# Gathering the first two expert blocks on TensorE in a fused vision block

## What was changed

Blocks 0 and 1 become fixed: the first 128 rows of expert 0 and of expert 1. Their tokens are not read back from HBM: VectorE compares each token's row number with the 256 slots (`onehot`), and TensorE multiplies the normalised rows by this 0/1 matrix, summing over the six tiles in a PSUM bank (`gather`), which gives the transposed blocks directly; most fillers in that stretch are gone. ScalarE copies a doubled upper part of the rows for it (`duplicate`). The table covers only the blocks from 2 on. The gates (reciprocal and product) go from VectorE to GpSimd, as a power and a product, just ahead of each tile's dispatch; the row number is reduced straight to an integer, without the conversion. The low part of expert 5's second weight goes from VectorE to GpSimd behind the last dispatch; rounding and low parts of experts 6 and 7 are spread between the steps of blocks 0 and 1, and all are done before VectorE takes block 2's tokens. The gates and token numbers of blocks 0 and 1 are loaded from HBM (`xgate`), and their outputs are formed after block 2's tokens.

```diff
@@ sync
+            sp.wait_ge(table_ready, 1)
             sp.wait_ge(scattered, 32 * TILES)
-            sp.wait_ge(table_ready, 1)
-            load_block(0)
-            load_block(1)
+            load_block(GB)
+            for g in range(GB):
+                at = 1 + g * CAP
+                sp.dma_start(xgate[:, g, :], xs[at:at + BLK, 0:C_IDX + 2]).then_inc(xg_ld, 16)
+            load_block(GB + 1)
@@ gpsimd
+            def gates(t):
+                n = ROWS[t]
+                pool.wait_ge(gexp_ready, t + 1)
+                nc.gpsimd.tensor_tensor(grec[0:n, t:t + 1], gsum[0:n, t:t + 1], minus[0:n, :], ALU.pow)\
+                    .then_inc(pool_step, 1)
+                pool.wait_ge(pool_step, t + 1)
+                nc.gpsimd.tensor_tensor(pay[0:n, t, C_GATE:C_GATE + 2], gexp[0:n, t, 0:2],
+                                        grec[0:n, t:t + 1].to_broadcast([n, 2]), ALU.mult).then_inc(gated, 1)
             def dispatch(t):
                 n = ROWS[t]
+                gates(t)
+                pool.wait_ge(gated, t + 1)
                 pool.wait_ge(row_ready, t + 1)
...
             for t in range(TILES - 3, TILES):
                 dispatch(t)
+            split_w2(EARLY - 1)
@@ tensor
+            def gather(t):
+                n = ROWS[t]
+                m = GB * BLK
+                if t == 0:
+                    pe.wait_ge(less_ready, TILES)
+                    mm(bank[0][:, 0:2 * m], onesh_sb[:, :], before_sb[:, TOK:TOK + 1].to_broadcast([TOK, 2 * m]),
+                       start=True, stop=False)
+                pe.wait_ge(oneh_ready, t + 1)
+                pe.wait_ge(xdup_ready, t + 1)
+                mm(bank[0][:, 0:m], pay[0:n, t, C_X:C_X + DA], oneh[0:n, t, :], start=False, stop=False)
+                last = mm(bank[0][:, m:2 * m], xdup[0:n, t, :], oneh[0:n, t, :], start=False, stop=(t == TILES - 1))
+                if t == TILES - 1:
+                    last.then_inc(gathered, 1)
...
-            fill(0, 4)
+            attended_t(TILES - 1)
+            gates_t(TILES - 2)
+            ranks(TILES - 3)
+            gather(0)
+            out_project(TILES - 1)
+            logits(TILES - 2)
+            gather(1)
+            gather(2)
+            gates_t(TILES - 1)
             ranks(TILES - 2)
-            fill(0, 4)
-            gates_t(TILES - 1)
-            fill(0, 2)
+            gather(3)
             logits(TILES - 1)
-            fill(0, 4)
             ranks(TILES - 1)
+            gather(4)
+            gather(5)
...
-            fill(3, 12)
-            pe.wait_ge(table_ready, 1)
+            fill(3, FILL_FIRST)
...
-            fill(3, FILL_TABLE)
-            pe.wait_ge(scattered, 32 * TILES)
-            fill(3, FILL_LANDED)
             pe.wait_ge(early_free, 1)
-            block_t(0)
-            fill(3, FILL_FIRST)
-            pe.wait_ge(lo_dve, 7)
-            pe.wait_ge(lo_pool, 9)
-            pe.wait_ge(b1_rows, 64)
+            pe.wait_ge(lo_dve, 2)
+            pe.wait_ge(lo_pool, 2)
+            pe.wait_ge(b1_rows, 32)
             pe.wait_ge(b2_split, 1)
-            expert = expert_of(0)
-            layer1(0, expert)
-            block_t(1)
+            layer1(0, 0)
+            for b in range(GB):
+                hidden_t(b)
+                if b + 1 < GB:
+                    layer1(b + 1, b + 1)
+                else:
+                    block_t(GB)
+                layer2(b, b)
+            pe.wait_ge(table_ready, 1)
+            pe.wait_ge(lo_dve, 4)
+            pe.wait_ge(lo_pool, 10)
+            pe.wait_ge(b1_rest, 32)
+            expert = expert_of(GB)
+            pe.wait_ge(late_low, 2)
+            layer1(GB, expert)
+            block_t(GB + 1)
@@ scalar, behind the loop over the tiles
-            for e in range(EARLY, E):
-                round_w2(e)
-                round_w1(e)
...
             tokens_high(0)
+            round_w2(EARLY)
             gelu(0, (0,))
             tokens_high(1)
             gelu(0, (1,))
+            hidden_high(0)
+            round_w1(EARLY)
+            gelu(1)
+            hidden_high(1)
+            for e in range(EARLY + 1, E):
+                round_w1(e)
+                round_w2(e)
+            tokens_high(2)
+            for b in range(GB):
+                output_cross(b)
+            gelu(GB)
+            tokens_high(GB + 1)
@@ vector
             def rows(t):
-                dve.wait_ge(gexp_ready, t + 1)
-                step(v.reciprocal(grec[0:n, t:t + 1], gsum[0:n, t:t + 1]))
-                v.tensor_scalar(pay[0:n, t, C_GATE:C_GATE + 2], gexp[0:n, t, 0:2], grec[0:n, t:t + 1], None, ALU.mult)
                 dve.wait_ge(rank_done, t + 1)
...
-                step(v.tensor_reduce(rowf[0:n, t, :], rowsel[0:n, b, :, :], AX.X, ALU.add))
-                v.tensor_copy(rowu[0:n, t, :], rowf[0:n, t, :]).then_inc(row_ready, 1)
+                v.tensor_reduce(rowsum[0:n, t, :], rowsel[:, :, 0:GB].rearrange("p j g -> p g j"), AX.X, ALU.add)
+                    v.tensor_reduce(rowu[0:n, t, :], rowsel, AX.X, ALU.add).then_inc(row_ready, 1)
+            def onehot(t):
+                n = ROWS[t]
+                dve.wait_ge(row_ready, t + 1)
+                v.tensor_tensor(oneh[0:n, t, :].rearrange("p (g s) -> p g s", g=GB), slots_sb[0:n, :, :],
+                                rowsum[0:n, t, :].unsqueeze(2).to_broadcast([n, GB, BLK]), ALU.is_equal)\
+                    .then_inc(oneh_ready, 1)
...
+            tokens_low(0)
             dve.wait_ge(count_done, 1)
...
+            tokens_low(1)
...
+            split_w2(EARLY)
+            hidden_low(0)
+            split_w1(EARLY)
+            hidden_low(1)
+            for e in range(EARLY + 1, E):
+                split_w1a(e)
+                split_w1b(e)
+                split_w2(e, late_low)
+            tokens_low(GB)
+            for b in range(GB + 1):
+                block_gates(b)
+            for b in range(GB):
+                output(b)
+            block_gates(GB + 1)
+            tokens_low(GB + 1)
             used = blocks_in_use(dve)
-            for b in range(NB):
+            for b in range(GB, NB):
```

More of the change, by code:

```diff
@@ L195, in vit_block @@
         moe = Region(nc, w_at + E * WCOLS * 4, top)
+        scratch = Region(nc, moe.at, top)
         xin = moe("xin", [BLK, 2, XIN])
+        over = scratch("over", [128, E, MAXB + GB])
+        blocks8 = scratch("blocks8", [128, E, E])
+        passed = scratch("passed", [128, 2, NB - GB, E])
+        rest = scratch("rest", [128, E])
+        tmp_nb = scratch("tmp_nb", [128, 2, NB - GB])
+        assert scratch.at <= moe.at
         xahi = moe("xahi", [DA, BLK], F32R)
@@ L200, in vit_block @@
         xb2 = moe("xb2", [DB + 2, BLK], F32R)
[L201 to L209, removed]
         hid = moe("hid", [BLK, F])
@@ L216, in vit_block @@
         tokblk = moe("tokblk", [BLK, NB], U32)
+        xgate = moe("xgate", [BLK, GB, C_IDX + 2])
+        same = moe("same", [128, NB])
+        inuse = moe("inuse", [128, NB2])
+        finals = moe("finals", [128, 2])
         early = Region(nc, w_at + EARLY * WCOLS * 4, top)
@@ L240, in vit_block @@
         am = second("am", [TOK, 2, GROUP, 2, LD])
+        xdup = second("xdup", [TOK, TILES, 2 * DB])
+        place = Region(nc, max(second.at, first.at), top)
+        place.at = second.at
+        place_oneh = place("oneh", [TOK, TILES, GB * BLK])
+        oneh = place_oneh
         ld_x = [sem(f"ld_x{t}") for t in range(TILES)]
@@ L315, in vit_block, with columns_of @@
         fixed = sem("fixed")
+        b1_rest = sem("b1_rest")
+        xg_ld = sem("xg_ld")
+        late_low = sem("late_low")
+        taken_first = sem("taken_first")
+        gathered = sem("gathered")
+        oneh_ready = sem("oneh_ready")
+        xdup_ready = sem("xdup_ready")
+        pool_step = sem("pool_step")
+        gated = sem("gated")
         dve_step = sem("dve_step")
+        def columns_of(b):
+            at, m = (b * BLK, GB * BLK) if b < GB else (0, BLK)
+            return slice(at, at + BLK), slice(m + at, m + at + BLK)
         def blocks_in_use(engine):
@@ L675, in _ @@
             project(TILES - 1)
-            for i in range(TILES + 1):
-                if i < TILES:
-                    scores(i)
+            for i in range(TILES):
+                scores(i)
                 if i >= 1:
@@ L898, in copy_second, with duplicate @@
                     .then_inc(hnt_copied, 1)
+            def duplicate(t):
+                n = ROWS[t]
+                act.wait_ge(hn_ready, TILES + t + 1)
+                fn(xdup[0:n, t, :].rearrange("p (a c) -> p a c", a=2),
+                   pay[0:n, t, C_X + DA:PAY].unsqueeze(1).to_broadcast([n, 2, DB]), ACT.Copy).then_inc(xdup_ready, 1)
             def gate_exp(t):
@@ L1153, in rows @@
             def rows(t):
-                n, b = ROWS[t], t % 2
-                dve.wait_ge(gexp_ready, t + 1)
-                step(v.reciprocal(grec[0:n, t:t + 1], gsum[0:n, t:t + 1]))
```

(83 more changed lines are left out.)

106 lines of the change are left out of this document (59 added, 47 removed).

## What the kernel has to compute

```python
h = tok(x, W, b); h = concat([cls_tok, h])                   # 16 x 37 x 192
h = h + attn(layernorm(h))
z = layernorm(h)
gates = softmax(z @ Wg + bg); topk_g, topk_i = top_k(gates, 2)
y[e] = gelu(z @ W1[e] + b1[e]) @ W2[e] + b2[e]                # 192 -> 768 -> 192
out = h + sum over the two chosen e of topk_g * y[e]
```

## The kernel as it stood

| what | value |
|---|---|
| median of 3 runs | 198.68 us (197.21 to 269.3) |
| profiled execution: its time, its span | 194.02 us, 192.2 us |
| busy, share of the span: TensorE, VectorE, ScalarE, GpSimd | 86%, 56%, 45%, 45% |
| granted TensorE clock, mean | 0.902 |
| granted clock from 91 to 110 us, from 127 to 181 us | 0.50, 1.00 |
| TensorE busy from 127 to 181 us | 53.62 of 54 us |
| blocks in use | 14 |

### Profiler output for the unedited kernel

One profiled execution on the slowest core, in us unless ns is written; L12 is line 12 of the kernel. 1 busy time (PEld: TensorE's weight loads), 2 busy tenths in 40 slices (PEclk: granted clock), 3 DMA queues, 4 the chain that ended last, 5 costly groups with the idle time before them and its releaser, 6 DMA issues.

```text
span 192.2 us, 3549 instructions
## 1 busy us (share of the span) xinstructions
PE 165.5 (86%) x1020; PEld 134.7 (70%) x1020; DVE 108.5 (56%) x370; ACT 86.7 (45%) x218; POOL 87.0 (45%) x70
## 2 busy tenths in 40 slices
PE   2589999979899829998999997799999999999730
PEld 1479665558878719985644344799999999999620
DVE  0046666589857993556374994455565555566300
ACT  3000179475676703623016801566655666666300
POOL 3013345367899760658988700033333333333430
PEclk9999999999999965588555599999999999999996
DMA  5999999999999998211899202213433333312122
GB/s 165 297 290 215 266 255 267 266 293 298 176 183 155 191 199 225 70 49 26 226 296 239 56 10 66 53 28 52 56 62 61 64 58 52 52 20 26 20 26 20
DMA packets 25160, 26.09 MB, mean 136 GB/s; under 512 B 4718, under 2 KB 21468, under 8 KB 25140
## 3 DMA queue, kind: packets, MB, share of 16 engines
q1 hardware_dynamic: 21364, 23.23, 51.4%
q0 software_dynamic: 3776, 2.61, 9.7%
HBM read 22.99 MB, written 7.25 MB: 157 GB/s over the span
## 4 chain that ended last, share of the span: by engine, by line
PE 34%; issue 22%; DMA 20%; DVE 8%; ACT 7%; POOLq 2%; SPq 2%; POOL 1%
DMA out_y<-y,tokblk 13%; PE bank L533 7%; PE bank L498 5%; DMA x_sb<-in_patches 4%; PE bank L623 3%; PE bank L520 3%; PE bank L634 3%; DMA dispatched<-pay,rowu 3%; DVE pay L1158 2%; PE bank L632 2%; POOLq L476 2%; PE bank L607 2%; PE bank L576 2%; POOL out_y L481 1%; PE bank L526 1%
## 5 line engine op out<-in xcount | busy, mean ns | idle before, releaser
L481 POOL DMA_INDIRECT out_y<-y,tokblk x14 | 21.9, 1566 | 55.2 <-DVE y L1273 52.3
L533 PE MATMUL bank<-rest_pack 111*128 111x512 bf16 x91 | 31.2, 471 | 5.3 <-ACT h L888 5.2
L758 PE MATMUL bank<-we,hthi 128*128 x84 | 25.9, 371 | 1.4 <-DVE htlo L1264 1.4
L760 PE MATMUL bank<-we,htlo 128*128 x84 | 21.1, 251 | 0.0
L397 POOL TENSOR_TENSOR rstd<-veps,nhalf 111x1 f32<-111x1 f32 (+1 forms) x12 | 7.0, 582 | 29.8 <-DVE veps L1001 29.8
L533 PEld LDWEIGHTS bank<-rest_pack 111*128 111x128 bf16 x91 | 9.5, 115 | 15.6 <-ACT h L888 5.9
L734 PE MATMUL bank<-we,xahi 128*128 x56 | 20.1, 358 | 0.3 <-DVE xb L1245 0.3
L498 PE MATMUL bank<-wtok_sb,x_sb 128*111 128x192 f32 (+1 forms) x72 | 14.7, 365 | 6.5 <-DMA wtok_sb<-in_w_tok 6.0
L430 POOL DMA_INDIRECT dispatched<-pay,rowu x12 | 17.5, 1461 | 3.6 <-issue 3.0
L498 PEld LDWEIGHTS bank<-wtok_sb,x_sb 128*111 128x111 f32 (+1 forms) x72 | 12.4, 187 | 8.4 <-DMA wtok_sb<-in_w_tok 6.6
L949 ACT ACTIVATE hid<-bank 128x384 f32<-128x384 f32 x28 | 13.8, 492 | 9.8 <-PE bank L734 9.8
(11 more groups left out here) (142 smaller groups left out, 384.4 us busy)
## 6 DMA issues: line engine op xcount, KB each, us to landing
raw<-in_w SPq DMA_DIRECT2D x8, 576.0 KB, 11.7
raw<-in_w_a SPq DMA_DIRECT2D x8, 384.0 KB, 8.3
raw<-in_w_bb SPq DMA_DIRECT2D x8, 384.0 KB, 7.3
dispatched<-in_pad_rows SPq DMA_DIRECT2D x1, 2131.5 KB, 24.7
dispatched<-in_pad_rows SPq DMA_DIRECT2D x1, 2030.0 KB, 29.7
x_sb<-in_patches SPq DMA_DIRECT2D x5, 333.0 KB, 8.8
raw<-in_w_b SPq DMA_DIRECT2D x8, 192.0 KB, 5.9
xin<-dispatched SPq DMA_DIRECT2D x14, 101.5 KB, 2.2
```

What stands on the lines that cost most here:

```text
L481: pool.indirect_dma_start(out, bass.IndirectOffsetOnAxis(ap=tokblk[:, b:b + 1], axis=0), y[:, b % 2, :], None, compute_op=ALU.add).then_in ...
L533: mm(bank[bk][:, 0:4 * 128], identh_sb[0:TOK, :], onesh_sb[:, :].unsqueeze(1).to_broadcast([TOK, 4, 128]), start=True, stop=True)
L758: mm(o[:, 0:2 * D], hthi[:, f, :], w, start=(f == 0), stop=False)
L760: mm(o[:, 0:D], htlo[:, f, :], w, start=False, stop=False)
```

## Measured

The edit cost 5.1% of the run time.

The changed kernel takes 203.2 us (median of 10 runs, 201.39 to 203.8); the kernel before, run beside it, takes 197.28 us (median). The ratio is 1.0506, 95% interval 1.0423 to 1.059: slower. The profiled execution of the changed kernel took 201.03 us with a span of 199.1 us, against 194.02 and 192.2 us before; the traces explain the 6.9 us between these two spans, and not the whole ratio.

What follows compares the result with a forecast made beforehand. Bounds: VectorE's held gate operation in attention, later GpSimd's dispatch queue. Two periods (8.9 us), less about 1 for outputs, plus 0.4 for an earlier start, were summed to about 8.5 us off 198.68: 190.0 us, between 186.0 and 195.0.

Steps and rivals of the forecast that it cites:

- a third block that starts near 118.5 us: First expert blocks: block 2 starts near 118.5 us with twelve blocks left, as block 0 does before with fourteen.
- 8.9 us for two blocks: Expert blocks: two block periods, at 4.45 us for a further block, are saved, 8.9 us.
- 1 for their outputs: Behind block 2's tokens: the outputs of blocks 0 and 1 come in a bunch and cost about 1 us.
- 0.4 for an earlier start: Start of block 2: near 118.5 us, against 118.90 for block 0 before; the earlier start gives 0.4 us.
- About 5 us of attention come back when the small gate operation leaves VectorE.: Attention: taking L1158 (4.28 us instead of some 0.2) and the conversion behind it off VectorE removes about 5 us.
- The gates add 1.2 us to each tile, and the queue still ends near 109 us.: GpSimd's dispatches: two operations add about 1.2 us a tile; four give back attention's 5 us, last scatter near 109 us.
- The gathers only take the place of filler matmuls.: TensorE before block 0: the gathers replace filler matmuls of the same order.
- Layer 1 of block 0 near 101 us.: First expert block: no longer waiting for the dispatches, layer 1 of block 0 can start near 101 us.
- Two blocks and the late experts' low parts fit before the tokens come.: VectorE before block 2: table, two blocks and both late experts' low parts, some 14 to 17 us, fit before 117 us.
- The rival, 201 us, in which attention gives nothing back and the gates add 7 us to the dispatch.: Attention to end: tokens near 124 us, then fourteen scatter-adds at 4.4 us each become the chain; slower given 0.05.

## Looking back

### Why the prediction was wrong

It forecast 190 us, some 8.5 us off, with a third block that starts near 118.5 us. (Its terms, 8.9 us for two blocks less 1 for their outputs plus 0.4 for an earlier start, make 8.3.) The kernel became slower, ratio 1.0506, and the third block (block 2) starts at 134.22 us, 6.95 us later than before. From there on both kernels take 64.9 us, so the outputs of the two early blocks cost nothing that shows. The main cause: the two early blocks didn't run in time that was free. TensorE's gathers, at half clock, let layer 1 of block 0 start only at 114.40 us, and VectorE's work beside the two blocks then held block 2 until 134.22.

Two pairs of runs show it, each with the last dispatch issued at nearly the same time. With the low part of expert 5's second weight moved from GpSimd back to VectorE, block 2 came 3.8 us earlier than in the changed kernel (130.39 against 134.22): a table operation that GpSimd had held for 1.91 us took 0.71, and layer 1 of block 0 had begun 1.0 us earlier. And with four parts of the change undone or moved (the gates and that low part back on VectorE, the one-hot reading from PSUM, the last expert's parts later), gathers of a quarter of the columns (thin gathers) brought block 2 4.3 us earlier than whole ones (125.01 against 129.31).

The rows of block 2 are dispatched 8.7 us later as well. Block 2 didn't wait for them: TensorE transposed them at 128.23 us without idle time before it. But free early blocks would have gained nothing either. In the kernel before, 10.23 us lie between the last dispatch and the first block, so the rows alone would have kept block 2 to about 117.36 + 10.23 = 127.6 us (an estimate), where it stood before.

Counted along the dispatches, in numbers of the two traces (a sum of distances, not a chain of waits): the last scatter was issued at 108.67 us before and at 117.36 after (+8.69). From there to block 2 it took 18.60 us before, with blocks 0 and 1 inside, and 16.86 after (-1.74). The sum is 6.95 us. So the early blocks gave back 1.7 us of the 8.4 us that they take in the kernel before. The same two distances in the other runs:

| kernel | last tile's norm, power operation | last dispatch | power to last dispatch | block 2 | last dispatch to block 2 |
|---|---|---|---|---|---|
| before | 94.03 | 108.67 | 14.64 | 127.27 | 18.60 |
| before, with the gates on GpSimd | 94.78 | 116.54 | 21.76 | 135.49 | 18.95 |
| after | 98.57 | 117.36 | 18.79 | 134.22 | 16.86 |
| after, one-hot from PSUM | 95.75 | 114.52 | 18.77 | 132.21 | 17.69 |
| after, gates on VectorE | 99.89 | 113.51 | 13.62 | 131.07 | 17.56 |
| after, W2 of expert 5 on VectorE | 98.78 | 117.60 | 18.82 | 130.39 | 12.79 |
| after, last expert's parts later | 99.96 | 118.74 | 18.78 | 132.98 | 14.24 |
| after, these four | 99.95 | 113.81 | 13.86 | 129.31 | 15.50 |
| after, these four and thin gathers | 99.80 | 113.47 | 13.67 | 125.01 | 11.54 |

The executions differ by up to 2.6 us already in when attention begins (the first tile's norm reads 46.09 us after and 48.05 before), so the distances in this table say more than the starts. The changed kernel had the earlier beginning: from the first tile's norm to the last tile's power operation it takes 52.48 us, against 45.98 before.

Point by point:

- *About 5 us of attention come back when the small gate operation leaves VectorE.* This failed. The operation (4.28 us) did go, but the next limit stood right behind it: the raw weights of an expert landed only at 75.08 us, ScalarE waited 4.24 us for them with the copy that releases TensorE behind them in its order, and TensorE's idle time grew from 4.24 to 5.84 us. With the gates put back, and the 4.28 us with them, the kernel became faster, not slower (ratio 1.0235 instead of 1.0506).
- *The gates add 1.2 us to each tile, and the queue still ends near 109 us.* The size was right, the end was not (117.36 us): from the last tile's norm to the last dispatch it takes 13.6 to 13.9 us with the gates on VectorE and 18.8 us with them on GpSimd, so 5 us over four tiles. What failed is that nothing paid for it. In the kernel before, the gates on GpSimd alone made the time 1.0387 times as long.
- *The gathers only take the place of filler matmuls.* This failed, and was perhaps the costliest step. A filler can be dropped; a gather has to be done, in its place in TensorE's order. The first gather, behind a one-hot that took 4.37 us, and the last rank products stand ahead of the last tile's output projection, so that tile's norm came at 97.75 us instead of 92.86, and GpSimd's power operation for it, which stands ahead of four tiles of dispatches, at 98.57 instead of 94.03. From the fifth tile's norm to the last tile's it takes 7.05 us before and 14.18 after. The same stretch took 9.08 us in the kernel before with the gates on GpSimd, with as many TensorE instructions (39) but a granted clock of 0.50 instead of 0.77, and 12.17 us with the four parts undone or moved, where the one-hot isn't held. By these differences (an estimate) some 2 us of the delay go with the lower clock, 3.1 with the gather and the rank products put ahead, and 2 with the held one-hot. From 93.43 to 111.72 us TensorE is almost without a gap at a granted clock of 0.50 (the 1.2 GHz level), with some 2 us of gathers for each of six tiles. With a quarter of the columns in each gather the ratio fell from 1.0506 to 1.017, the most that one edit did, if not clearly more than the gates, and from two executions only; beside the four other edits it fell from 1.0166 to 0.9984, and there the intervals don't overlap.
- *Layer 1 of block 0 near 101 us.* It came at 114.40. This could have been seen in the trace before: the last tile's row numbers, without which its tokens can't be gathered, were made only at 105.12 us there (108.10 after).

```profile
105.12 0.16 DVE L1163 CAST rowu<-rowf 37x2 uint32<-37x2 f32 x1
```

- *Two blocks and the late experts' low parts fit before the tokens come.* They didn't. The rows' delay alone would have put block 2 near 127.6 us; VectorE released it only at 134.22: a table operation took 1.91 us instead of some 0.23 while GpSimd subtracted, layer 2 of block 0 waited for VectorE, and the last expert's parts (3.1 us) came after both blocks.
- *The rival, 201 us, in which attention gives nothing back and the gates add 7 us to the dispatch.* Its first half is what happened (the gates' share was 5 us, not 7), and its time lies 2 us below the measured median, but its chain is another: it put the loss in the scatter-adds of the outputs at the end, and the end of the kernel is as long as before.

The parts don't add up. Undone one at a time, the gates, the held one-hot, W2's subtraction and the last expert's parts take 0.027, 0.020, 0.021 and 0.015 off the ratio, 0.083 in all; undone together 0.034. The last of the four, 0.015, isn't clear of noise. Three lines run side by side to block 2, TensorE's gathers, VectorE's queue and the scattered rows, and when one is shortened the next holds: with W2 moved, for example, TensorE waited 1.43 us for the rows, and block 2 still for the last expert's low part. Only with thin gathers as well does block 2 come earlier than before, 125.01 against 127.27 us, and then the last expert's parts, made beside the later blocks, take 2.4 us there (29.1 us for six blocks instead of 26.7): 0.9984, no difference. Why the granted clock stays at 0.50 from 79 to 93 us in the changed kernel, where it was 0.74 before, was not tried separately. TensorE had been idle for 5.84 us just ahead of it, but that isn't the reason by itself: with the gates back on VectorE it was idle for 2.85 us there, less than the 4.24 before, and the clock from 79 to 93 us was 0.50 all the same.

How much of the whole loss that clock makes is open, and it may be much. Beside these experiments the kernel before took 192.7 to 193.9 us in thirteen executions with a mean granted clock of 0.90, and 194.9 to 198.1 us in sixteen with 0.87 to 0.89; the changed kernel had 0.85 to 0.87 in every execution. So up to some 4 of its 10 us could go with the clock (an estimate from the medians 193.4 and 197.4), which the change would then have lowered in a way that no run isolates.

### What to carry to other kernels

Before counting on a removed stall, look for what the engines behind it wait for next; here a wait of 4.24 us for a transfer took the place of a 4.28 us operation. Work that replaces fillers is no longer free: it has a place in the engine's order, and whatever stands behind it, here the last tile's norm and with it the whole dispatch, moves too. Late data need not be what a stage waits for: look at the wait that ended last, here VectorE's, before blaming the queue. Check also the earliest moment at which the last input of a new early stage exists, from the trace, before giving that stage a start.

### What the runs showed of the hardware

- A small VectorE operation can be held by GpSimd for many times its length, and for the one-hot it was decided by where an operand lies: with both inputs in SBUF it took 4.37 us for two tiles while GpSimd subtracted, and 0.42 us each with the row numbers in PSUM, during the same subtraction. The Trainium skill, page "SBUF — State Buffer", section "Who interferes with whom", says that a VectorE instruction with two SBUF inputs contends with a GpSimd instruction that reads SBUF, and that one with at most one SBUF input (outside the two-port modes) doesn't; the trace agrees.
- A scalar operation on VectorE (`inuse`, 0.23 us alone) was also held, it seems, by an indirect transfer that GpSimd issued, with nothing else on GpSimd: it took 0.71 us and ended with the issue. In the kernel before, a table operation of the same kind took 0.70 us, to 108.34 us, and an issue ended at 108.36.
- A gather product's time doesn't shrink with its columns in proportion: with 64 instead of 256 columns a pair of them took 0.67 us instead of 1.06, both at a granted clock of 0.50.
